# Ending the hyperbolic layer and routing the tokens: two looped stages become one unrolled stage

## The diff under test

`hyp_finish` and `route` are merged into `finish_and_route`, whose batches are unrolled in place of a loop. In batch `b` VectorE computes the scales of `b`, the rows of `b + 1`, the choice and ranks of `b`, and then the state, the new `x` and the moments of `b + 1`. ScalarE takes the squares of `b + 1` between the rows of `b`. `x` stays in SBUF and is normalized from there; it is still stored to `x3`, and no longer loaded from it. The expert weights go into the tensor of the edge sums, each expert after the sums at its place have been read, from SyncE's queue. The calls of the scatters and the gate's matmuls are the same in number and shape.

```diff
 @block.sync
+                for b in range(2):
+                    load(b)
...
+                next_expert = 0
+                for b in range(NB):
+                    sp.wait_ge(x_made, (b + 1) * T)
+                    nc.sync.dma_start(tiles_of(c.x3, b), x[:, b % 2, :, :]).then_inc(stored[b % 2], 16)
+                    if b + 2 < NB:
+                        sp.wait_ge(xn_made, (b + 1) * T)
+                        sp.wait_ge(stored[b % 2], 16 * (b // 2 + 1))
+                        load(b + 2)
+                    while next_expert < NX and (next_expert + 1) * EXPERT <= (b + 1) * T * B_ACC:
+                        load_expert(next_expert)
+                        next_expert += 1
 @block.gpsimd
-                with pool.Fori(1, NB // 2) as pair:
-                    for p in range(2):
-                        pool.wait_ge(place_made, pair * 2 + p + 1)
-                        gone(1 - p, pair + p)
-                        scatter(pair, p)
+                for b in range(NB):
+                    pool.wait_ge(place_made, b + 1)
...
 @block.vector
+                def finish_rows(b):     
+                def finish_state(b):
...
+                    for i in range(T):
+                        v.scalar_tensor_tensor(x[:, b % 2, i, :], hc[:, i, :], ball[:, i:i + 1], x[:, b % 2, i, :], ALU.mult, ALU.add).then_inc(x_made, 1)
+                    for i in range(T):
+                        dve.wait_ge(x_made, b * T + i + 1)
+                        op = v.bn_stats(stats[:, i, :], x[:, b % 2, i, :])
+                    chain(op)
+                    for i in range(T):
+                        op = v.bn_aggr(mv[:, i, :], stats[:, i, :])
+                    op.then_inc(mv_made, 1)
...
+                finish_rows(0)
...
+                finish_state(0)
+                for b in range(NB):
+                    scales(b)
+                    if b + 1 < NB:
+                        finish_rows(b + 1)
+                    choose(b)
+                    rank_rows(b)
+                    if b + 1 < NB:
+                        finish_state(b + 1)
 @block.scalar
+                for b in range(NB):
+                    act.wait_ge(shift_made, b + 1)
+                    if b >= 2:
+                        act.wait_ge(scattered[b % 2], 16 * 2 * T * (b // 2))
+                    for i in range(T + 1):
+                        if i < T:
+                            nc.scalar.activation(xn[:, b % 2, i, 0:D], x[:, b % 2, i, :], ACT.Identity, bias=shift[:, i:i + 1], scale=rstd[:, i:i + 1]).then_inc(xn_made, 1)
+                        if i >= 1:
...
+                            nc.scalar.copy(xt[:, i - 1, :], c.bank[(i - 1) % 2][:, 0:D]).then_inc(xt_made, 1)
+                        if i < T and b + 1 < NB:
+                            square_of(b + 1, i)
+                    if b + 1 < NB:
+                        root_norm(b + 1)
+                    act.wait_ge(gap_made, b + 1)
+                    nc.scalar.activation(share[:, 1, :], gap[:, :], ACT.Exp).then_inc(e2_made, 1)
+                    if b + 1 < NB:
+                        tanh_norm(b + 1)
+                        root_variance(b + 1)
```

More of the change, by code:

```diff
@@ L44 @@
 UPW = B1 + D
+EXPERT = UPW + FB * D
 REG = (NT + 1) * P
@@ L1667, in _, with finish_and_route @@
                 project(NB - 1, 1)
-def hyp_finish(nc, c, w, acc):
+def finish_and_route(nc, c, w, acc, weights):
     MAX_NORM = 0.95
@@ L1772, in route @@
[L1772 to L1786, removed]
+        stats = sb("stats", [P, T, 6])
+        mv = sb("mv", [P, T, 2])
+        sd = sb("sd", [P, T])
+        rstd = sb("rstd", [P, T])
+        shift = sb("shift", [P, T])
+        xn = sb("xn", [P, 2, T, ROW])
@@ L1787, in route @@
+        xt = sb("xt", [P, T, D])
         wgate = sb("wgate", [P, 2, NX])
@@ L1801, in route @@
         place = sb("place", [P, 2, 2 * T], I32)
[L1802 to L1805, removed]
+        loaded, stored, scattered = ([sem(f"{s}{p}") for p in range(2)] for s in ("loaded", "stored", "scattered"))
+        w_loaded, set_up, experts_loaded, dv = (sem(s) for s in ("w_loaded", "set_up", "experts_loaded", "dv"))
+        row_made, squared, norm_made, clamped_made, th_made, x_made = (sem(s) for s in (
+            "row_made", "squared", "norm_made", "clamped_made", "th_made", "x_made"))
+        mv_made, sd_made, shift_made, xn_made, turned, xt_made, gated = (sem(s) for s in (
+            "mv_made", "sd_made", "shift_made", "xn_made", "turned", "xt_made", "gated"))
+        gap_made, e2_made, mask_made, counted, place_made = (sem(s) for s in ("gap_made", "e2_made", "mask_made", "counted", "place_made"))
         with nc.Block() as block:
@@ L1808, in _, with load, load_expert @@
             def _(sp):
+                def load(b):
+                    nc.sync.dma_start(x[:, b % 2, :, :], tiles_of(c.x2, b)).then_inc(loaded[b % 2], 16)
+                    nc.sync.dma_start(h[:, b % 2, :, :], tiles_of(c.b_table, b)).then_inc(loaded[b % 2], 16)
+                def load_expert(e):
+                    nc.sync.dma_start(weights[:, e, 0:W1].rearrange("p (c n) -> p c n", n=FF), w["L1_ffn_W1"][e].rearrange("(c p) n -> p c n", p=P)).then_inc(experts_loaded, 16)
+                    nc.sync.dma_start(weights[:, e, UPW:].rearrange("p (k n) -> p k n", k=FB), w["L1_ffn_W2"][e].rearrange("(k p) n -> p k n", p=P)).then_inc(experts_loaded, 16)
+                    nc.sync.dma_start(weights[:, e, B1:UPW], spread_row(w["L1_ffn_b2"].rearrange("e d -> (e d)")[e * D:(e + 1) * D], D)).then_inc(experts_loaded, 16)
+                    nc.sync.dma_start(weights[:, e, W1:B1], w["L1_ffn_b1"].rearrange("e (k p) -> p e k", p=P)[:, e, :], allow_slow_non_contiguous=True).then_inc(experts_loaded, 16)
+                for b in range(2):
+                    load(b)
                 for ch in range(2):
@@ L1819, in _ @@
+                assert next_expert == NX
+                for p in range(2):
+                    sp.wait_ge(stored[p], 16 * (NB // 2))
+                sp.wait_ge(experts_loaded, 16 * 4 * NX)
             @block.gpsimd
             def _(pool):
[L1821 to L1828, removed]
+                for b in range(NB):
+                    pool.wait_ge(place_made, b + 1)
@@ L1839, in _ @@
-                with pool.Fori(1, NB // 2) as pair:
-                    for p in range(2):
-                        pool.wait_ge(place_made, pair * 2 + p + 1)
-                        gone(1 - p, pair + p)
-                        scatter(pair, p)
-                gone(1, NB // 2)
+                            nc.gpsimd.indirect_dma_start(c.routed, bass.IndirectOffsetOnAxis(ap=place[:, b % 2, k * T + i:k * T + i + 1], axis=0),
+                                                         xn[:, b % 2, i, :], None).then_inc(scattered[b % 2], 16)
@@ L1846, in _ @@
+                for p in range(2):
+                    pool.wait_ge(scattered[p], 16 * 2 * T * (NB // 2))
             @block.vector
@@ L1848, in _ @@
                 v = nc.vector
-                v.tensor_scalar(before[:, :], c.ramp_row[:, :], c.ramp_col[:, 0:1], None, ALU.is_gt)
-                v.tensor_scalar(base[:, 0, :], c.ramp_row[:, 0:REGIONS], float(REG), None, ALU.mult)
-                dve.wait_ge(w_loaded, 64)
-                v.tensor_tensor(bgate[:, 0, :], bgate[:, 0, :], bgate[:, 1, :], ALU.add).then_inc(set_up, 1)
-                dve.wait_ge(set_up, 1)
-                def work(b, pair, p, more):
-                    f.scales(dve, nc, b, p)
-                    if more:
-                        f.moments(dve, nc, b + 1, pair + p, 1 - p)
-                    def chain(op, n):
-                        op.then_inc(dv, 1)
-                        dve.wait_ge(dv, b * V + n)
-                        dve.sem_inc(passed_v, 1)
-                    dve.wait_ge(gated, 1 + (b + 1) * T)
+                chained = [0]
@@ new lines, in chain @@
+                def chain(op):
+                    op.then_inc(dv, 1)
+                    chained[0] += 1
+                    dve.wait_ge(dv, chained[0])
+                def finish_rows(b):
+                    sums = acc[:, b * T * B_ACC:(b + 1) * T * B_ACC].rearrange("p (t k) -> p t k", t=T)
+                    chain(v.tensor_scalar(den[:, :], sums[:, :, D], 1e-10, None, ALU.add))
+                    chain(v.reciprocal(den[:, :], den[:, :]))
+                    dve.wait_ge(loaded[b % 2], 32 * (b // 2 + 1))
+                    for i in range(T):
+                        v.scalar_tensor_tensor(hc[:, i, :], sums[:, i, 0:D], den[:, i:i + 1], h[:, b % 2, i, 0:D], ALU.mult, ALU.add).then_inc(row_made, 1)
@@ new lines, in finish_state @@
+                def finish_state(b):
+                    dve.wait_ge(norm_made, b + 1)
+                    v.tensor_scalar(clamped[:, :], norm[:, :], 1e-15, None, ALU.max).then_inc(clamped_made, 1)
+                    dve.wait_ge(clamped_made, b + 1)
+                    chain(v.reciprocal(ball[:, :], clamped[:, :]))
+                    dve.wait_ge(th_made, b + 1)
```

(152 more changed lines are left out.)

29 lines of the change are left out of this document (13 added, 16 removed).

## What the kernel has to compute

```python
# end of _L1_gnn_ref; agg = segment sum over edges of h_src * ex / (se + 1e-10)
h_combined = h + agg
un = norm(h_combined, axis=-1); h_poincare = tanh(max(un, 1e-15)) * h_combined / max(un, 1e-15)
norms = norm(h_poincare, axis=1)
y = where(norms > 0.95, h_poincare * (0.95 / (norms + 1e-8)), h_poincare)
x = x + y
# start of _L1_ffn_ref, on xn = _layernorm(x)
gate_logits = xn @ Wg + bg + bias
topk_vals, topk_idx = top_k(gate_logits, 2); topk_w = softmax(topk_vals)
# then, for the chosen experts only in this kernel:
h = relu(xn @ W1[e] + b1[e]); out += topk_w * (h @ W2[e] + b2[e])
```

## The kernel as it stood

| what | value |
|---|---|
| median of 3 runs | 7273.16 us |
| the profiled execution, its own time | 7283.38 us |
| its span in the profile | 7281.6 us |
| `hyp_finish`, first square on ScalarE to last store issued | 5872.1 to 6051.7 us |
| first instruction of `route` on VectorE | 6056.8 us |
| first normalized row of `route` on ScalarE | 6091.5 us |
| scatter issues of `route` on GpSimd (L1831) | 196, 970 ns each, 190.2 us busy |
| last scatter issued | 6390.3 us |
| first matmul of the experts | 6437.8 us |
| DMA busy share and rate, 5900 to 5950 us | 0.64, 210 GB/s |
| DMA busy share and rate, 6150 to 6200 us | 0.42, 126 GB/s |

### Its profile

The page is one execution under the profiler, slowest core; times in us unless marked ns, Lnnn a source line. Parts: engine busy times, 40 slices in busy tenths (PEclk is TensorE's granted clock), DMA queues, the critical chain, the costliest instruction groups (busy, mean ns, idle before and its releaser), DMA issues. The chain is left out here.

```text
span 7281.6 us, 106401 instructions
## 1 busy us (share of the span) xinstructions
PE 4869.2 (67%) x22295; PEld 3530.9 (48%) x22296; DVE 4482.5 (62%) x16263; ACT 2421.8 (33%) x5034; POOL 3877.9 (53%) x3787
## 2 busy tenths in 40 slices
PE   6577777767676478856756666666666612469999
PEld 5355555545454345545533434343333302458888
DVE  5576767667676767645556666666666654444444
ACT  4333333333332134423433333333333333412222
POOL 0677777777775200001147777777777702634444
PEclk8555555555555789978877777777777755589999
DMA  4222222222222521114434443434444455344444
GB/s 128 69 58 57 58 57 59 58 58 57 58 58 58 152 69 66 70 68 152 126 104 107 106 107 106 107 106 107 107 106 106 105 164 177 127 88 67 68 68 63
DMA packets 482594, 661.54 MB, mean 91 GB/s; under 512 B 115620, under 2 KB 367461, under 8 KB 482181
## 3 DMA queue, kind: packets, MB, share of 16 engines
q0 software_dynamic: 173680, 387.99, 23.1%
q1 hardware_dynamic: 296829, 261.38, 11.9%
q10 hardware_dynamic: 11776, 9.46, 0.4%
HBM read 510.73 MB, written 147.77 MB: 90 GB/s over the span
## 5 line engine op out<-in xcount | busy, mean ns | idle before, releaser
L695 POOL DMA_INDIRECT ea_rows<-a_table,ea_src_now x1664 | 1607.9, 966 | 650.4 <-issue 469.3
L695 POOL DMA_INDIRECT eb_rows<-b_table,eb_src_now x1664 | 1602.7, 963 | 566.1 <-issue 473.1
L942 PE MATMUL bank<-ea_msg,ea_hot 128*128 128x136 f32 x3328 | 1136.1, 497 | 86.0 <-DVE ea_msg L819 83.7
L942 PE MATMUL bank<-eb_rows,eb_hot 128*128 128x257 f32 x3328 | 1068.4, 457 | 83.2 <-DVE eb_hot L823 82.0
L942 PEld LDWEIGHTS bank<-ea_msg,ea_hot 128*128 128x128 f32 x3328 | 882.4, 330 | 207.2 <-issue 104.2
L841 DVE TENSOR_TENSOR b_sums<-b_sums,bank 128x257 f32 x1664 | 704.3, 423 | 249.7 <-PE bank L942 180.7
L841 DVE TENSOR_TENSOR a_sums<-a_sums,bank 128x136 f32 x1664 | 490.0, 294 | 392.6 <-PE bank L942 349.2
L942 PEld LDWEIGHTS bank<-eb_rows,eb_hot 128*128 128x128 f32 x3328 | 584.2, 213 | 270.4 <-issue 111.5
L2102 POOL DMA_INDIRECT out<-ex_y,ex_token x212 | 351.0, 1656 | 520.0 <-DVE ex_y L2196 504.0
L1550 POOL TENSOR_TENSOR x_hp<-x_hp,hp_b_out 128x1792 f32<-128x1792 f32 x14 | 55.4, 3954 | 1047.1 <-DMA x_hp<-x 1047.1
L823 DVE TENSOR_SCALAR eb_hot<-ramp_row,eb_place,eb_weight 128x128 f32<-128x128 f32 x1664 | 577.6, 369 | 22.7 <-ACT eb_weight L865 22.7
(11 more groups left out here) (492 smaller groups left out, 8298.2 us busy)
## 6 DMA issues: line engine op xcount, KB each, us to landing
ex_xs<-routed SPq DMA_DIRECT2D x212, 129.5 KB, 2.1
ea_rows<-a_table,ea_src_now POOLq DMA_INDIRECT x1664
eb_rows<-b_table,eb_src_now POOLq DMA_INDIRECT x1664
swt<-st_swt SPq DMA_DIRECT2D x14, 1792.0 KB, 6.5
hp_swt<-swt SPq DMA_DIRECT2D x14, 1792.0 KB, 12.3
b_table<-hp_rows SPq DMA_DIRECT2D x14, 903.0 KB, 6.6
hf_h<-b_table SPq DMA_DIRECT2D x14, 903.0 KB
x_gp<-x SPq DMA_DIRECT2D x14, 896.0 KB, 5.2
```

Of the source, the lines that this page charges most:

```text
L695: nc.gpsimd.indirect_dma_start(rows[:, p, s, :], None, table, bass.IndirectOffsetOnAxis(ap=src_now[:, p, s:s + 1], axis=0)).then_inc(gathe ...
L942: nc.tensor.matmul(ring[k % Q][:, 0:width], hot[:, k // Q % 2, k % Q, :], rhs, start=True, stop=True).then_inc(summed, 1)
```

## Measured

Run time went down by 1.6%.

The changed kernel takes 7162.73 us (median of 4 runs, 7159.01 to 7167.45) against 7275.99 us for the kernel before (4 runs, 7273.09 to 7280.93): a ratio of 0.9843, 95% interval 0.9831 to 0.9855. That is 113 us less. The forecast was 7209 us and 64 us less; the measured time lies under its range.

What follows compares the result with a forecast made beforehand. No engine is full; a chain over VectorE, ScalarE and TensorE bounds each batch at 30.5 us. Last places at 6304 against 6371.9 us give 68 us less, minus 4 us for DMA waits: 7209 us, range 7180 to 7250 us.

Steps and rivals of the forecast that it cites:

- the break, the reload, the early weights and the wait for landed scatters: Between and in the two stages: removing them frees the first normalized rows, held up until 6091.51 us; no separate sizes.
- the period of 30.5 us: Merged stage: time per batch, the summed chain from normalized rows round to the next; thirteen periods give 6285 us.
- logits to places 9.5 us: Routing of each batch: from the gate's logits to the places made, taken from the profile before, 9.5 us.
- rows to logits: Each batch, first normalized row to logits: 9.6 us before, 11.6 us with the squares sharing ScalarE.
- new `x` to rows: End of each batch's chain: new x 2.8 us, statistics 2.4 us, aggregates, root and shift 2.0 us.
- clamp to new `x`: Finish of each batch: 3.2 us before, less 1.0 us for the tanh table loaded ahead, 2.2 us.
- The squares' price: ScalarE, between the normalized rows: squares of 0.61 us each, plus table load and root, estimated to add 2 us per batch.
- The end of the chain: After the statistics of new x: aggregates, root and shift, estimated at 2.0 us per batch.
- one load saved, for the tanh: ScalarE, clamp to new x: the tanh table is loaded ahead, 1.0 us less per batch.
- The first rows: Batch 0 of the merged stage: first new x at about 5881.1 us, normalized rows at 5888.3 us.
- The DMA waits: Merged stage: loads, stores, scatters and experts overlap on DMA; 4 us taken off the 68 us gain.
- the way to "slower": Late loads of x and h share DMA engines: 6 us wait per batch, period 36.5 us, about 7287 us; slower had 0.07.

## Looking back

### Why the direction was right and the size was not

**What the change brought, by parts.** The main cause of the 113 us is the interleaving: VectorE computes the finished rows of the next batch, and ScalarE their squares and square root, while the current batch goes through transposes and gate. With the interleaving alone taken away the kernel took 7243.7 us instead of 7162.7 us, 81 us; with it go 26 of ScalarE's table loads, which come back when it is taken away. The next part is a semaphore increment that VectorE did after each of 17 waits per batch and no longer does: with these put back alone 7183.6 us, 21 us (28 us in that run's trace of the stage). With both put back 7260.5 us, 13 us under the kernel before: that much is left to everything else, the merged and unrolled stage, the dropped reload and wait, and the moved weights.

**The bound and the direction** were forecast rightly. A batch costs the length of a chain over VectorE, ScalarE and TensorE; the forecast said that merging puts finish and moments in series with routing and still shortens the whole. Its text put the gain on what is removed: the break, the reload, the early weights and the wait for landed scatters. With these removed and the stage unrolled, but without the interleaving and with the increments, the kernel gained only 13 us. The interleaving, worth 81 us, was in the forecast's sum, which left the rows of the next batch off the chain, but the text named only the squares of it, as a cost, and put no price on what it gives. The batch went from 12.9 + 20.1 = 33.0 us to 26.85 us, and the last places came 119 us sooner after the last edge addition.

**The step that failed: the period of 30.5 us.** The chain was summed as 11.6 + 9.5 + 2.2 + 7.2 us; the trace has 10.8 + 7.2 + 2.4 + 6.6 us. The mis-sized term is "logits to places 9.5 us". It was read off the loop before (6101.10 to 6110.6 us) and carried over, although the diff drops the increments in exactly this chain. With them put back it takes 9.0 us (6041.82 to 6050.83 us), the seven dependent additions in it span 2.07 us again instead of 1.40 us, at 170 ns each in both, the batch takes 28.85 us, and the kernel 7183.6 us, which lies inside the forecast's range. The same comparison stood in the trace before: dependent operations came 0.20 us apart in the finishing loop, which had waits and no increments, and 0.32 us and more apart in the routing loop:

```profile
6008.71 0.17 DVE L1747 TENSOR_TENSOR hf_norm<-hf_norm,hf_ball 128x7 f32<-128x7 f32 x1
6008.91 0.17 DVE L1748 TENSOR_SCALAR hf_over<-hf_norm 128x7 f32<-128x7 f32 x1
...
6105.43 2.07 DVE L1889 TENSOR_TENSOR ro_base<-ro_base,bank 128x16 f32<-128x16 f32 x7 [1.28 <-PE bank L1954]
```

Of the 3.65 us per batch by which the period was too long, 2.3 us lie in this term: 2.0 us are the increments, and what makes up the last 0.3 us wasn't tried. The other terms were off by less: rows to logits 0.8 us and new `x` to rows 0.6 us too long, clamp to new `x` 0.2 us too short. Over 13 periods the 3.65 us are 47 us of the 60 us by which the last places (6243.9 us, forecast 6304 us) were missed; 11 us more lie at the first rows.

**The squares' price** was set at 2 us per batch on ScalarE's path and was 1.1 to 1.2 us: rows to logits took 10.8 us with them, 9.6 us in the kernel before and 9.7 us in the merged stage with the squares moved away (6049.06 to 6058.73 us). The end of the chain (aggregates, root, shift) was set at 2.0 us and took 1.4 us, from 6010.15 to 6011.53 us; the root's table had been loaded by then (from 6002.99 us on).

**The table loads.** The forecast counted one load saved, for the tanh. The trace shows two per batch: ScalarE goes from 56 table loads in the two stages (four per batch) to 30. In the run without interleaving there are 56 again. The exponential is followed by the tanh without a load between, and the root of the variance by the next batch's rows, squares and root. By the Trainium skill, ScalarE: Activation LUTs, section "Table sets: the hidden batching unit", exp and tanh are in one set and exp and sqrt are not; the trace agrees. By the Trainium skill, the same page, section "What ACT_TABLE_LOAD costs", a switch is about 2.66 us with a drain; in the run without interleaving a load takes 1.28 us and the next function starts right behind it (the load at 6037.55 us, the root at 6038.84 us), and the measurement decides.

**The first rows** were forecast at 5888.3 us and came at 5877.0 us. 9 us of these 11 are the profiled run's: the stage before ended 9.0 us sooner, within its scatter from run to run.

**The DMA waits**, taken off with 4 us, and with 6 us per batch in the way to "slower", did not come. VectorE's rows waited 7.3 us for `h`, all of it in the first batch, with 182 to 224 GB/s moving from 5900 to 6200 us:

```profile
L1785 DVE SCALAR_TENSOR_TENSOR fr_hc<-b_sums,fr_den,fr_h 128x256 f32<-128x256 f32 x98 | 40.0, 479 | 7.8 <-DMA fr_h<-b_table 7.3
```

**The break between the stages** is a gap of 40 us in the profile before, and much of it was not the break. With nothing changed but the queue that issues the expert weights, SyncE behind the loads of `x` instead of ScalarE in front of its own work, the kernel before got 19 us faster and the gap 24 us shorter. In the merged stage without interleaving and with the increments the missing gap is eaten by the period: 35.1 us against 33.0 us, 27 us over 13 batches. By the timelines that is because statistics and aggregates, 3.0 us per batch, no longer run under ScalarE's rows; this wasn't tried alone.

**GpSimd.** The forecast named the wait for landed scatters among what the change takes away, and gave it no price. Rightly so: with it put back the kernel took 7159.7 us. In the loop before, GpSimd's issues and this wait were the pace: taking away VectorE's increments there moved the time by a factor of 0.9994 (0.9984 to 1.0004) and the period from 20.1 to 19.8 us.

What stays open: the 28 us of the increments in the trace are 21 us between the medians. The same 28 us stand in the stage with and without interleaving; what comes back lies in the stage of the experts, whose code is the same in all five and spans 826.6 to 827.2 us in the three traces of the merged stage without increments and 818.9 and 819.8 us in the two with them. Why it does so wasn't tried. How the 81 us divide between the overlap and the saved table loads wasn't tried either.

### What to carry to other kernels

Before you carry a duration between two events from one version of a chain to another, look at what lies between its operations as well as at the operations: seven additions of 170 ns spanned 1.40 or 2.07 us. Removing a wait or an instruction pays only on the chain that sets the pace; taking away the same increments gave no difference that could be shown (6 us, within the noise) in a loop paced by GpSimd's scatters and 21 us in a stage paced by the chain over VectorE, ScalarE and TensorE, so both experiments are needed to value them. When two loops over the same batches are merged, the gain is in the order within the batch, work of the next batch placed in the waits of this one; merging, with all else of the change but these two parts, gave 13 of 113 us.

### What the runs showed of the hardware

A semaphore increment by VectorE as an instruction of its own, behind a wait, costs about 0.12 us: 17 of them made a batch 2.0 us longer, and raised the pitch of dependent 128x16 additions from 0.20 to 0.32 us. By the Trainium skill, VectorE: DVE Perf Modes, section "The DRAIN you can't avoid", a semaphore after each of eight copies costs nothing over one after the last. No run here compares these two: in both kernels each dependent operation increments the semaphore that the next one waits for, and the price above is that of a further instruction.

Some operations of GpSimd and VectorE were longer where the two engines worked side by side. GpSimd's scatter issues took 0.97 us before (at most 1.00 us), and in the merged stage up to 1.28 us; in the batch shown here the longer ones lie where VectorE runs its rows of new `x` (2.86 us from 6004.96 us on) or of the next batch's sums (2.86 us from 6011.84 us on). In the timeline after:

```profile
6005.48 1.20 POOL L1762 DMA_INDIRECT routed<-fr_xn,fr_place  x1 [0.30 <-issue]
6006.99 1.28 POOL L1762 DMA_INDIRECT routed<-fr_xn,fr_place  x1 [0.31 <-issue]
...
6008.57 0.97 POOL L1762 DMA_INDIRECT routed<-fr_xn,fr_place  x1 [0.30 <-issue]
```

And one small operation on VectorE, 0.17 us before, took 0.39 to 0.40 us in 12 of 14 batches of the merged stage. Each of these started 0.54 or 0.55 us after GpSimd's first scatter of a batch; one that started as far behind it (5895.87 us) still took 0.17 us:

```profile
L1796 DVE TENSOR_SCALAR fr_over<-fr_norm x14: 170/396/400, 5869.2 to 6219.0; 128x7 f32<-128x7 f32 x14
```

The latter is 0.2 us per batch on the path, the 0.2 us by which clamp to new `x` was longer than forecast; what the two engines share there wasn't tried.
